# Windows of 100 nodes instead of 50 in the edge-count stage of a graph layer, with the loop's register arithmetic written as expressions

## The chip, the cores and the metric

The kernel is one program on one core of a Trainium2 chip. The metric is the device time of one execution in microseconds, the median of several runs; lower is better. The trace is one further profiled execution. Engines are called by their names in the profile: PE is the matrix engine (PEld its weight loads), DVE the vector engine, ACT the scalar engine, POOL and SP the other two. A name with a q behind it (DVEq, PEldq) is the instruction sequencer of that engine.

## The reference

The reference is two layers of a graph transformer on 1250 nodes with 768 features, with mixture-of-experts layers between them. The stage that matters here serves both graph layers. They work on a list of 20,000 edges, sorted by destination:

```python
src = randint(..., (20000,), 0, 1250)
dst = (1250 * uniform(..., (20000,)) ** 2.0).astype(int32)
_o = argsort(dst, stable=True); src = src[_o]; dst = dst[_o]
# first layer (12 heads), attention over the edges into each node
e = leaky_relu(a1[src] + a2[dst], negative_slope=0.2)
w = exp(e - m[dst]);  alpha = w / segment_sum(w, dst)[dst]
agg = segment_sum(alpha[:, :, None] * ft[src], dst)
# second layer, normalised sum over the edges into each node
out = segment_sum(h[src] * norm[:, None], dst)
```

Because the destination is the square of a uniform number, low nodes have many more edges than high ones. Both layers use the edges only through how often each pair (source, destination) occurs. The kernel therefore first makes the matrix AT of edge counts, 1250 sources by 1250 destinations, and then works with dense matrices.

## The kernel before, in words

Each engine has its own program, and semaphores order them. The stage that builds AT lies between the projection of the first layer's linear attention (L686) and the first layer's edge attention (L1760 on DVE, L914 and L923 on PE).

The 20,000 edges lie in 160 tiles (ET) of 125 (T) edges, one edge per partition. A source is split into its rest `s % 125` and its block `s // 125` (NT = 10 blocks). ES holds for each edge that rest, and a key `10 * dst + block`. A window is a stretch of WD = 50 destinations, so it has KW = 500 keys; there are NW = 25 windows. For one edge tile, DVE builds two one-hot matrices: OHS, 125 edges x 128 source rests (L1708), and OHK, 125 edges x KW keys of the window (L1710). PE multiplies them (L830) into the PSUM bank of the window, a tile of 128 x 500 in fp32, and adds over the tiles of the window. Then a small product with zeros (L841) signals `acc_done`, and ACT copies the bank into AT (L1243), 50 destinations at once.

Which tiles touch which window depends on the data. An earlier part finds it on the chip (`span`, `table`), and DVE and PE read the table into registers (L1652, L763), one entry for each window. Tiles are taken in turns of SLOTS = 3: a window of n turns runs a loop of n rounds, with three tiles in each, and at least 2 turns for a window. There are three buffers of OHS and OHK, one for each slot. DVE waits with `oh_free` until PE has used a slot's buffers in the turn before; PE waits with `oh_ready` for both one-hots of a slot. The loops are real loops on the engines. The wait values and the tile numbers are register values: `formed_r`, `tile_r` and `done_r` are held in registers and stepped by a constant once a turn; `table` packs the turns and the first tile of a window in one number, `turns * 1024 + tile`, whose high part is used directly as the end of the loop, which steps by 1024.

The windows use the PSUM banks in rotation: bank `w % WB` with WB = 4, so PE waits for the copy of window w - 4 before window w. In the first 20 windows, PE also does one round of other work ahead of its first tile: `turn_round(w)` (L817), six products of 128 x 128 that form half of a block's features F, into banks 6 and 7; ACT empties it in six small copies (`empty_round`, L1234) before it waits for `acc_done` of the window. So PE's order in a window is: round, tiles, zeros; ACT's order is: round, copy of the window. DVE's is: tiles only. When all windows are copied (`at_ready`), DVE goes on to edge attention at L1760.

Of the kernel before, what the change touches and what calls it, by code (L numbers as in the profile page):

```python
# [9 lines left out]
ALU = mybir.AluOpType  # L10
ACT = mybir.ActivationFunctionType
# [3 lines left out]
N = 1250  # L15
NT, T = 10, 125
# [25 lines left out]
LOWEST = -3e38  # L42
ROUND_P = float(3 << 29)
MAGIC = float(3 << 22)
WD = 50
NW = N // WD
KW = WD * NT
WB = 4
SLOTS = 3
TURNS = -(-ET // SLOTS)  # L50
TBITS = 1024
ETP = TURNS * SLOTS
WSLOTS = 6
DEN_AT = {3: (1, 3), 7: (5, 7), 9: (9,)}
RSLOTS = 3
# [91 lines left out]
def graph_transformer(nc, xn_d, y_d, x, src, dst, gW, gWT, gWresT, attnT, w0, wp0, bp0, rwT, rb, ewT, eb,  # L147
# [511 lines left out]
    def _(pe):  # L659
# [158 lines left out]
                                        start=True, stop=True)  # L818
            last.then_inc(tr_filled, 1)

        formed_r = nc.tensor.alloc_register("formed_r")
        nc.tensor.reg_mov(formed_r, 0)
        for w in range(NW):
            ps = PS[:, w % WB, 0:KW]

            def counted(first):
                formed = nc.tensor.snap(formed_r, min_val=0, max_val=2 * SLOTS * TURNS * NW)
                for k in range(SLOTS):
                    pe.wait_ge(oh_ready, formed + 2 * k + 2)
                    nc.tensor.matmul(ps, OHS[:, k, :], OHK[:, k, :], start=(first and k == 0), stop=True,  # L830
                                     skip_group_check=True).then_inc(oh_free, 1)
                nc.tensor.reg_alu(formed_r, formed_r, 2 * SLOTS, ALU.add)

            if w < len(TRR):
                turn_round(w)
            if w >= WB:
                pe.wait_ge(at_ready, w - WB + 1)
            counted(True)
            with nc.tensor.Fori(1, turns_of[w]):
                counted(False)  # L840
            nc.tensor.matmul(ps[:, 0:16], zeros, zeros[:, 0:16], start=False, stop=True,  # L841
                             skip_group_check=True).then_inc(acc_done, 1)


# [320 lines left out]
    def _(act):  # L1165
# [71 lines left out]
        act.wait_ge(iota_done, 1)  # L1237
        nc.scalar.activation(F[:, :, :, D:D + 1], P2.unsqueeze(3), ACT.Copy).then_inc(f_ready, 1)
        for w in range(NW):
            if w < len(TRR):  # L1240
                empty_round(w)
            act.wait_ge(acc_done, w + 1)
            nc.scalar.activation(AT[:, :, w * WD:(w + 1) * WD], PS[0:T, w % WB, 0:KW].rearrange("p (d s) -> p s d", s=NT),  # L1243
                                 ACT.Copy).then_inc(at_ready, 1)

        def keep_rows(L, t):

# [204 lines left out]
    def _(dve):  # L1452
# [74 lines left out]
        for t in range(NT):  # L1527
# [47 lines left out]
            if t == 3:  # L1575
                ps = full(J.at["rng"])
                V.tensor_copy(span[:, 0:2, :].rearrange("p a b -> p (a b)"), ps[0:1, 0:2 * NW]).then_inc(dve_emptied, 1)
                V.drain()
                V.tensor_tensor(span[:, 3, :], span[:, 0, :], span[:, 1, :], ALU.add)
                V.tensor_scalar(span[:, 2, :], span[:, 0, :], -1.0, float(ET), ALU.mult, ALU.add)  # L1580
                V.drain()


                V.tensor_scalar(span[:, 3, :], span[:, 3, :], float(-ET), float(SLOTS + 1), ALU.add, ALU.max)
                V.drain()
                V.tensor_scalar(span[:, 7, :], span[:, 3, :], 1.0 / SLOTS, 0.5 - 0.5 / SLOTS, ALU.mult, ALU.add)
                V.drain()
                V.tensor_scalar(span[:, 6, :], span[:, 7, :], MAGIC, None, ALU.add)
                V.drain()
                V.tensor_scalar(span[:, 3, :], span[:, 6, :], -MAGIC, None, ALU.add)  # L1590
                V.drain()
                V.tensor_scalar(span[:, 6, :], span[:, 3, :], float(-SLOTS), float(ETP), ALU.mult, ALU.add)
                V.drain()
                V.tensor_tensor(span[:, 2, :], span[:, 2, :], span[:, 6, :], ALU.min)
                V.drain()
                V.scalar_tensor_tensor(out=span[:, 4, :], in0=span[:, 3, :], scalar=float(TBITS), in1=span[:, 2, :], op0=ALU.mult,
                                       op1=ALU.add)
                V.drain()
                V.tensor_copy(table, span[:, 2:5, :])
                V.drain().then_inc(table_ready, 1)  # L1600

                ps = full(J.at["attn_vec"])
                V.tensor_copy(vv, ps[:, 0:2 * H]).then_inc(dve_emptied, 1)
                V.drain()
                vzf = vz.rearrange("p a b -> p (a b)")
                step = AR + 2
                for side in range(2):
                    for r in range(2):
                        o = side * 32 + r
                        V.tensor_copy(vzf[r * D:(r + 1) * D, o:o + 5 * step + 1:step],  # L1610
                                      vv[r * D:(r + 1) * D, side * H + r:side * H + r + H - 1:2])
                V.drain().then_inc(vz_ready, 1)
# [29 lines left out]
        for r in range(18):  # L1642
# [6 lines left out]
            V.scalar_tensor_tensor(out=QT[:, r // 3, o:o + n], in0=ps[:, 0:n], scalar=0.0, in1=TQ[:, r % 4 // 2, r % 2, 0:n],  # L1649
                                   op0=ALU.max, op1=ALU.add).then_inc(dve_emptied, 1)  # L1650
            for w in range(r, NW, 18):
                window[w] = nc.vector.value_load(table[0:1, 2, w:w + 1], min_val=2 * TBITS, max_val=(TURNS + 1) * TBITS - 1)  # L1652
        V.drain()

        def normal_rows(t):
# [35 lines left out]

        V.memset(zeros, 0.0)
        V.drain().then_inc(iota_done, 1)
        tile_r, end_r, done_r = (nc.vector.alloc_register(r) for r in ("tile_r", "end_r", "done_r"))
        nc.vector.reg_mov(done_r, 0)
        for w in range(NW):
            nc.vector.reg_alu(tile_r, window[w], TBITS - 1, ALU.bitwise_and)
            nc.vector.reg_alu(end_r, window[w], (1 << 20) - TBITS, ALU.bitwise_and)
            if w == 0:
                nc.vector.engine_nop().then_inc(oh_free, SLOTS)  # L1700
            with nc.vector.Fori(0, nc.vector.snap(end_r, min_val=2 * TBITS, max_val=TURNS * TBITS), TBITS):
                done = nc.vector.snap(done_r, min_val=0, max_val=SLOTS * TURNS * NW)
                tile = nc.s_assert_within(nc.vector.snap(tile_r, min_val=0, max_val=TBITS - 1), 0, ETP - SLOTS,
                                          skip_runtime_bounds_check_because=
                                          "a window's first tile is at most ETP less the tiles of its turns")
                for k in range(SLOTS):
                    dve.wait_ge(oh_free, done + k + 1)
                    V.tensor_scalar(OHS[:, k, :], io128, ES[:, 0, bass.ds(tile + k, 1)], None,  # L1708
                                    ALU.is_equal).then_inc(oh_ready, 1)
                    V.tensor_scalar(OHK[:, k, :], iok, ES[:, 1, bass.ds(tile + k, 1)], -float(KW * w), ALU.subtract,  # L1710
                                    ALU.is_equal).then_inc(oh_ready, 1)
                nc.vector.reg_alu(tile_r, tile_r, SLOTS, ALU.add)
                nc.vector.reg_alu(done_r, done_r, SLOTS, ALU.add)

        dve.wait_ge(at_ready, NW)
        dve.wait_ge(tr_emptied, len(TRR))

        def denominators(u):
# [396 lines left out]
```

## Time and profile before

| | us |
|---|---|
| median of 3 runs | 1937.4 (1933.66 to 1938.2) |
| the profiled execution, its own time | 1933.66 |
| its span in the profile | 1931.8 |
| PE busy in the span | 1793.4 (93%) |
| DVE busy in the span | 720.4 (37%) |
| ACT busy in the span | 391.6 (20%) |

The span runs from the first to the last recorded instruction. Busy time counts an instruction from its start to its end, so overlapping matrix products and their tails are in it. The line of a group (L1710) is the line of the kernel that issued it. In a view in order of time, the bracket at the end of a row says how long the engine stood idle before that instruction, and what ended the idle time.

### The profile page before, as it was taken

The page shows a single profiled execution, that of the slowest core. Times are in us where ns is not written, and L with a number is a line of the kernel's source. Part 1 is how long each engine was busy: PE and PEld are TensorE (multiplying, and loading weights), DVE is VectorE, ACT ScalarE, POOL GpSimd, SP SyncE. Part 2 cuts the span into 40 slices and gives each one's busy share as a digit, 9 for nine tenths or more (in the row PEclk, how much of TensorE's full clock was granted, in tenths as well). Part 3 has the DMA queues.
Part 4 walks back from the last instruction along what each step waited for, and adds up shares of the span by engine and source line. Part 5 has one row for each costly group of instructions (what it writes and reads, how often), then busy time and mean ns, then how long its engine had stood idle before and what let it go on. Part 6 is the DMA issues. An engine that isn't in the chain of part 4 may idle for free.

```text
span 1931.8 us, 24018 instructions
## 1 busy us (share of the span) xinstructions
PE 1793.4 (93%) x7984; PEld 1091.3 (56%) x7985; DVE 720.4 (37%) x1790; ACT 391.6 (20%) x1030; POOL 130.2 (7%) x170
## 2 busy tenths in 40 slices
PE   7999999988999986899988999999999999599995
PEld 4556566433333344566657855555588579465563
DVE  4211322498988887211116211151111124522121
ACT  2341220043112222111013321000211211222121
POOL 0000000000000000111124000000000000022221
PEclk9999999999999998899998999999999999799898
DMA  6003100000001013355546101010010022545575
GB/s 191 1 1 118 57 0 1 31 1 1 32 32 45 30 38 147 131 191 189 191 148 175 39 27 49 0 49 1 1 49 1 0 82 87 210 125 138 163 190 134
DMA packets 53755, 149.56 MB, mean 77 GB/s; under 512 B 9394, under 2 KB 20038, under 8 KB 53157
## 3 DMA queue, kind: packets, MB, share of 16 engines
q1 hardware_dynamic: 34101, 88.97, 13.2%
q0 software_dynamic: 12032, 37.59, 7.7%
q10 hardware_dynamic: 7536, 21.85, 3.2%
q8 instruction: 54, 0.88, 0.2%
q14 instruction: 32, 0.26, 0.0%
HBM read 117.92 MB, written 37.83 MB: 81 GB/s over the span
## 4 chain that ended last, share of the span: by engine, by line
PE 80%; DVE 10%; DMA 4%; issue 3%; DVEq 2%; ACT 0%; POOL 0%; ACTq 0%; SPq 0%; POOLq 0%
PE PS L686 24%; PE PS L1005 10%; PE PS L696 8%; PE PS L1115 5%; PE PS L1135 4%; PE PS L759 4%; PE PS L1087 4%; DVE WRA L1760 4%; PE PS L1073 4%; PE PS L1046 4%; PE PS L914 2%; DMA WS<-in_fW 2%; PE PS L923 2%; PE PS L830 2%; DVE WRB L1760 2%
## 5 line engine op out<-in xcount | busy, mean ns | idle before, releaser
L686 PE MATMUL PS<-WS,XT 128*125 128x384 f32 x960 | 312.4, 487 | 1.4 <-issue 1.4
L686 PEld LDWEIGHTS PS<-WS,XT 128*125 128x125 f32 x960 | 179.9, 188 | 128.9 <-issue 2.6
L1005 PE MATMUL PS<-WS,XGT 128*128 x600 | 199.6, 490 | 0.0
L1005 PEld LDWEIGHTS PS<-WS,XGT 128*128 128x128 f32 x600 | 113.1, 192 | 74.5 <-issue 2.2
L696 PE MATMUL PS<-XT,WS 128*128 128x416 f32 (+1 forms) x432 | 151.2, 512 | 0.0
L1760 DVE SCALAR_TENSOR_TENSOR WRA<-RB,U,AT 125x500 f32<-125x500 f32 (+1 forms) x240 | 140.0, 646 | 3.9 <-ACT AT L1243 1.1
L1894 DVE TENSOR_TENSOR YS<-PS,EBB 128x768 f32<-128x768 f32 x48 | 46.0, 957 | 246.1 <-PE PS L1005 191.5
L696 PEld LDWEIGHTS PS<-XT,WS 128*128 128x128 f32 x432 | 81.6, 189 | 69.2 <-issue 69.2
L1115 PE MATMUL PS<-WS,XGT 128*128 x288 | 104.5, 516 | 10.3 <-DMA WS<-in_fW 9.2
L914 PE MATMUL PS<-WRA,F 125*64 125x500 f32 (+1 forms) x480 | 100.9, 539 | 10.7 <-DVE WRA L1760 10.1
L579 POOL DMA_INDIRECT XG<-xn_rows,IDX x53 | 52.1, 983 | 759.4 <-DVEq L1855 642.8
L1135 PE MATMUL PS<-WS,HT 128*128 x276 | 92.9, 486 | 1.5 <-DVE YS L1894 1.5
L1316 ACT ACTIVATE XGT<-PS 128x384 f32<-128x384 f32 x102 | 44.5, 488 | 227.8 <-DVE YS L1894 176.4
L830 PE MATMUL PS<-OHK,OHS 125*128 125x500 bf16 x207 | 75.7, 383 | 13.4 <-DVE OHK L1710 5.8
L1115 PEld LDWEIGHTS PS<-WS,XGT 128*128 128x128 f32 x288 | 56.5, 203 | 46.9 <-issue 17.7
L1046 PE MATMUL PS<-XT,WS 128*128 128x250 f32 x360 | 78.9, 380 | 0.6 <-issue 0.6
L686 PE MATMUL PS<-WS,QT 128*125 128x384 f32 x240 | 78.9, 486 | 0.0
L686 PE MATMUL PS<-WS,QK 128*125 128x384 f32 x240 | 77.6, 486 | 0.0
L1393 ACT ACTIVATE HF<-PS,DT 125x384 f32<-125x384 f32 x40 | 23.2, 581 | 263.0 <-PE PS L686 263.0
L759 PE MATMUL PS<-XT,WS 128*128 128x416 f32 (+1 forms) x216 | 76.1, 513 | 0.0
L1087 PE MATMUL PS<-HH,AT 125*125 125x384 f32 x400 | 73.6, 344 | 1.9 <-DVE HH L1981 1.9
L1046 PEld LDWEIGHTS PS<-XT,WS 128*128 128x128 f32 x360 | 69.1, 193 | 9.3 <-issue 1.0
(310 smaller groups left out, 2051.1 us busy)
## 6 DMA issues: line engine op xcount, KB each, us to landing
WS<-in_ewT SPq DMA_DIRECT2D x8, 2304.0 KB, 10.6
WS<-in_fW SPq DMA_DIRECT2D x16, 1152.0 KB, 8.3
WS<-in_w SPq DMA_DIRECT2D x5, 2304.0 KB, 10.3
expert_rows<-YS ACTq DMA_DIRECT2D x25, 384.0 KB, 2.3
xn_rows<-XN ACTq DMA_DIRECT2D x20, 336.0 KB
RB<-expert_rows SPq DMA_DIRECT2D x12, 488.3 KB
WS<-in_wp SPq DMA_DIRECT2D x2, 2304.0 KB, 11.9
WS<-in_W SPq DMA_DIRECT2D x2, 2304.0 KB, 8.1
```

Source lines behind the costliest of these rows:

```text
L686: last = nc.tensor.matmul(ps[0:T, 0:HC], lhsT[:, k, t * T:(t + 1) * T], w[:, k, b * HC:(b + 1) * HC], start=(k == 0), stop=(k == KC - 1))
L696: last = nc.tensor.matmul(ps[:, 0:n], w[:, k, q * P:(q + 1) * P], rhs[:, k, o:o + n], start=(k == 0), stop=(k == KC - 1))
L759: last = nc.tensor.matmul(ps[:, 0:n], w[:, k, q * P:(q + 1) * P], XT[:, k, o:o + n], start=(k == 0), stop=(k == KC - 1))
L830: nc.tensor.matmul(ps, OHS[:, k, :], OHK[:, k, :], start=(first and k == 0), stop=True, skip_group_check=True).then_inc(oh_free, 1)
L914: last = nc.tensor.matmul(num[j * D:(j + 1) * D], F[:, s, 2 * p + j, 0:D], WR[k % WSLOTS][:, j, 0:n], start=(s == 0), stop=(s == NT - 1), ...
L1005: last = nc.tensor.matmul(PS[:, 4 + 2 * a + b, 0:HC], XGT[:, a, k, :], WS[:, bass.ds(slot, 1), k * C + b * HC:k * C + (b + 1) * HC].rearra ...
L1046: last = nc.tensor.matmul(ps[:, 0:n], w[:, k, q * P:(q + 1) * P], XT[:, k, o:o + n], start=(k == 0), stop=(k == KC - 1))
L1073: last = nc.tensor.matmul(ps[:, 0:n], HH[:, v, s, q * P:(q + 1) * P], AT[:, s, o:o + n], start=(s + v == 0), stop=(s == NT - 1 and v == 1))
L1087: last = nc.tensor.matmul(ps[0:T, 0:HC], AT[:, s, t * T:(t + 1) * T], HH[:, v, s, b * HC:(b + 1) * HC], start=(s + v == 0), stop=(s == NT ...
L1115: last = nc.tensor.matmul(PS[:, 2 + a, 0:FH], XGT[:, a, k, :], WS[:, bass.ds(slot, 1), k * FH:(k + 1) * FH].rearrange("p a b -> p (a b)"), ...
L1135: last = nc.tensor.matmul(PS[:, 5 + b, 0:HC], HT[:, k, :], WS[:, bass.ds(slot, 1), o:o + HC].rearrange("p a b -> p (a b)"), start=(k == 0) ...
L1760: V.scalar_tensor_tensor(out=WR[k % WSLOTS][:, j, 0:nt * T], in0=RBS[u % RSLOTS][:, j, 0:nt * T], scalar=U[:, s, h:h + 1], in1=AT[:, s, t0 ...
```

## The change

The window is 100 destinations wide instead of 50 (WD), and there are 13 windows (NW), of which the last covers only 50 real nodes. A window has KW = 1000 keys. That is more than one PSUM bank holds, so a window takes two neighbouring banks with 500 keys each; WB = 3 windows rotate over banks 0 to 5. For each tile, DVE builds one OHS of 128 and one OHK of 1000 columns, and PE makes two products with the same OHS, one for each half of OHK. ACT copies each half of a window by itself (`HW` = 50 destinations), the second half of the last window left out. The rounds of L817 are placed two at a time in the first ten windows (`FT_AT`) instead of one at a time in the first twenty.

The registers change too. The table packs `turns * 256 + tile`; the loops step by 1, and the wait values and tile numbers are expressions of the loop's register (`u * SLOTS + k + 1`, `t0 + j * SLOTS + k`) instead of registers that are stepped.

```diff
-WD = 50
-NW = N // WD
+WD = 100
+NW = -(-N // WD)
 KW = WD * NT
-WB = 4
+WB = 3
+HW = WD // 2
-TBITS = 1024
+FT_AT = {t: t for t in range(NT)}
@@ tensor
-        formed_r = nc.tensor.alloc_register("formed_r")
-        nc.tensor.reg_mov(formed_r, 0)
         for w in range(NW):
-            ps = PS[:, w % WB, 0:KW]
-
-            def counted(first):
-                formed = nc.tensor.snap(formed_r, min_val=0, max_val=2 * SLOTS * TURNS * NW)
+            n = turns_of[w]
+            done_before = nc.tensor.snap(done_before + turns_of[w - 1]) if w else 0
+            ps = [PS[:, 2 * (w % WB) + b, 0:KW // 2] for b in range(2)]
+
+            def counted(u, first):
                 for k in range(SLOTS):
-                    pe.wait_ge(oh_ready, formed + 2 * k + 2)
-                    nc.tensor.matmul(ps, OHS[:, k, :], OHK[:, k, :], start=(first and k == 0), stop=True,
-                                     skip_group_check=True).then_inc(oh_free, 1)
-                nc.tensor.reg_alu(formed_r, formed_r, 2 * SLOTS, ALU.add)
-
-            if w < len(TRR):
-                turn_round(w)
+                    pe.wait_ge(oh_ready, u * (2 * SLOTS) + 2 * k + 2)
+                    for b in range(2):
+                        last = nc.tensor.matmul(ps[b], OHS[:, k, :], OHK[:, k, b * (KW // 2):(b + 1) * (KW // 2)],
+                                                start=(first and k == 0), stop=True, skip_group_check=True)
+                    last.then_inc(oh_free, 1)
+
+            if w in FT_AT:
+                for q in range(2):
+                    turn_round(2 * FT_AT[w] + q)
             if w >= WB:
-                pe.wait_ge(at_ready, w - WB + 1)
-            counted(True)
-            with nc.tensor.Fori(1, turns_of[w]):
-                counted(False)
-            nc.tensor.matmul(ps[:, 0:16], zeros, zeros[:, 0:16], start=False, stop=True,
+                pe.wait_ge(at_ready, 2 * (w - WB + 1))
+            counted(done_before, True)
+            with nc.tensor.Fori(1, n) as j:
+                counted(done_before + j, False)
+            nc.tensor.matmul(ps[1][:, 0:16], zeros, zeros[:, 0:16], start=False, stop=True,
                              skip_group_check=True).then_inc(acc_done, 1)
@@ scalar
         for w in range(NW):
-            if w < len(TRR):
-                empty_round(w)
+            if w in FT_AT:
+                for q in range(2):
+                    empty_round(2 * FT_AT[w] + q)
             act.wait_ge(acc_done, w + 1)
-            nc.scalar.activation(AT[:, :, w * WD:(w + 1) * WD], PS[0:T, w % WB, 0:KW].rearrange("p (d s) -> p s d", s=NT),
-                                 ACT.Copy).then_inc(at_ready, 1)
+            for b in range(2):
+                o = w * WD + b * HW
+                if o < N:
+                    nc.scalar.activation(AT[:, :, o:o + HW], PS[0:T, 2 * (w % WB) + b, 0:KW // 2].rearrange(
+                        "p (d s) -> p s d", s=NT), ACT.Copy).then_inc(at_ready, 1)
@@ vector
-                V.scalar_tensor_tensor(out=span[:, 4, :], in0=span[:, 3, :], scalar=float(TBITS), in1=span[:, 2, :], op0=ALU.mult,
+                V.scalar_tensor_tensor(out=span[:, 4, :], in0=span[:, 3, :], scalar=256.0, in1=span[:, 2, :], op0=ALU.mult,
-                window[w] = nc.vector.value_load(table[0:1, 2, w:w + 1], min_val=2 * TBITS, max_val=(TURNS + 1) * TBITS - 1)
+                window[w] = nc.vector.value_load(table[0:1, 2, w:w + 1], min_val=2 * 256, max_val=TURNS * 256 + 255)
-        tile_r, end_r, done_r = (nc.vector.alloc_register(r) for r in ("tile_r", "end_r", "done_r"))
-        nc.vector.reg_mov(done_r, 0)
         for w in range(NW):
-            nc.vector.reg_alu(tile_r, window[w], TBITS - 1, ALU.bitwise_and)
-            nc.vector.reg_alu(end_r, window[w], (1 << 20) - TBITS, ALU.bitwise_and)
+            done_before = nc.vector.snap(done_before + n) if w else 0
+            t0, n = nc.vector.snap(window[w] & 255), nc.vector.snap(window[w] >> 8)
             if w == 0:
                 nc.vector.engine_nop().then_inc(oh_free, SLOTS)
-            with nc.vector.Fori(0, nc.vector.snap(end_r, min_val=2 * TBITS, max_val=TURNS * TBITS), TBITS):
-                done = nc.vector.snap(done_r, min_val=0, max_val=SLOTS * TURNS * NW)
-                tile = nc.s_assert_within(nc.vector.snap(tile_r, min_val=0, max_val=TBITS - 1), 0, ETP - SLOTS,
+            with nc.vector.Fori(0, n) as j:
+                u = done_before + j
+                tile = nc.s_assert_within(t0 + j * SLOTS, 0, ETP - SLOTS, skip_runtime_bounds_check_because=
                 for k in range(SLOTS):
-                    dve.wait_ge(oh_free, done + k + 1)
+                    dve.wait_ge(oh_free, u * SLOTS + k + 1)
                     V.tensor_scalar(OHS[:, k, :], io128, ES[:, 0, bass.ds(tile + k, 1)], None,
                                     ALU.is_equal).then_inc(oh_ready, 1)
                     V.tensor_scalar(OHK[:, k, :], iok, ES[:, 1, bass.ds(tile + k, 1)], -float(KW * w), ALU.subtract,
                                     ALU.is_equal).then_inc(oh_ready, 1)
-                nc.vector.reg_alu(tile_r, tile_r, SLOTS, ALU.add)
-                nc.vector.reg_alu(done_r, done_r, SLOTS, ALU.add)
-
-        dve.wait_ge(at_ready, NW)
+        dve.wait_ge(at_ready, N // HW)
```

## Rows read from the trace of the kernel before

**Rows 1.** The page: the span.

```profile
span 1931.8 us, 24018 instructions
```

**Rows 2.** Stage in stretches: us; busy (count) PE, PEld, DVE, ACT, POOL; clock, DMA.

```profile
387.42:418.00 30.58, 26.67 (x106) 10.09 (x105) 28.54 (x127) 11.55 (x42) 0.00 (x0) 1.00 0.00 1
...
sum 101.79, PE 87.69 PEld 33.34 DVE 93.54 ACT 41.45 POOL 0.00; mean PE 21.92 PEld 8.33 DVE 23.39 ACT 10.36 POOL 0.00
```

**Rows 3.** Waits of the stage, 371 to 474.2 us: total us, times, longest.

```profile
PEld PS L830 <- DVE OHK L1710: 62.6, 172, 1.0
```

**Rows 4.** Instruction groups of the stage: busy us, mean ns, idle before.

```profile
L830 PE MATMUL PS<-OHK,OHS 125*128 125x500 bf16 x207 | 75.7, 383 | 13.4 <-DVE OHK L1710 5.8 <-ACT AT L1243 0.7
L1710 DVE TENSOR_SCALAR OHK<-iok,ES 125x500 bf16<-125x500 f16 x207 | 71.3, 344 | 0.1
L1708 DVE TENSOR_SCALAR OHS<-io,ES 125x128 bf16<-125x128 bf16 x207 | 51.7, 250 | 7.8 <-PE PS L830 6.1 <-DVEq L1700 0.8 <-issue 0.3
```

**Rows 5.** DVE in order of time (start us, us): turns and a window's end.

```profile
406.53 0.25 DVE L1708 TENSOR_SCALAR OHS<-io,ES 125x128 bf16<-125x128 bf16 x1
406.70 0.34 DVE L1710 TENSOR_SCALAR OHK<-iok,ES 125x500 bf16<-125x500 f16 x1
406.96 0.25 DVE L1708 TENSOR_SCALAR OHS<-io,ES 125x128 bf16<-125x128 bf16 x1
...
407.89 0.25 DVE L1708 TENSOR_SCALAR OHS<-io,ES 125x128 bf16<-125x128 bf16 x1
...
408.90 0.34 DVE L1710 TENSOR_SCALAR OHK<-iok,ES 125x500 bf16<-125x500 f16 x1
409.42 0.25 DVE L1708 TENSOR_SCALAR OHS<-io,ES 125x128 bf16<-125x128 bf16 x1 [0.18 <-PE PS L830]
...
427.12 0.25 DVE L1708 TENSOR_SCALAR OHS<-io,ES 125x128 bf16<-125x128 bf16 x1 [0.57 <-PE PS L830]
```

**Rows 6.** DVE's sequencer by source line: ns min/median/max, first and last start.

```profile
L1708 DVEq FUSED_REGOPS  x207: 53/57/66, 372.2 to 472.2; - x104
L1710 DVEq FUSED_REGOPS  x207: 57/57/77, 372.4 to 472.4; - x104
...
L1707 DVEq ALU_OP  x138: 40/40/45, 372.5 to 472.1; - x138
...
L1701 DVEq COMPARE_BRANCH  x69: 50/56/73, 373.3 to 472.6; - x69
```

**Rows 7.** PEld and PE in order of time, from one window into the next.

```profile
399.90 0.10 PEld L830 LDWEIGHTS PS<-OHK,OHS 125*128 125x128 bf16 x1 [0.33 <-DVE OHK L1710]
...
400.13 0.74 PEld L817 LDWEIGHTS PS<-WBD,XT 128*125 128x125 f32 x6
400.79 0.10 PEld L830 LDWEIGHTS PS<-OHK,OHS 125*128 125x128 bf16 x1
...
400.90 0.59 PE L830 MATMUL PS<-OHK,OHS 125*128 125x500 bf16 x2
```

**Rows 8.** In order of time: a window's first products, the DVE build they free.

```profile
388.29 0.93 PE L830 MATMUL PS<-OHK,OHS 125*128 125x500 bf16 x3
...
388.82 0.26 DVE L1708 TENSOR_SCALAR OHS<-io,ES 125x128 bf16<-125x128 bf16 x1
```

**Rows 9.** ACT in order of time: a round emptied, and a window's copy.

```profile
410.50 1.34 ACT L1234 ACTIVATE F<-PS,P 125x64 f32<-125x64 f32 x6
...
414.03 0.59 ACT L1243 ACTIVATE AT<-PS 125x500 fp32r<-125x500 f32 x1 [2.20 <-PE PS L841]
```

**Rows 10.** The start of the execution, in order of time: the key constant, the input.

```profile
2.23 0.54 POOL L562 IOTA iok_i<- 125x500 int32 x1
...
7.94 1.02 DVE L1493 BATCH_NORM_STATS2 stats<-X 125x6 f32<-125x384 f32 x2 [1.06 <-DMA X<-in_x]
```

**Rows 11.** Just after the stage, PE at a lower clock, in order of time.

```profile
475.66 6.04 PE L914 MATMUL PS<-WRA,F 125*64 125x500 f32 x16 [2.22 <-DVE WRA L1760]
```

**Rows 12.** A stretch just after the stage; columns as in rows 2.

```profile
474.00:484.00 10.00, 8.34 (x36) 2.45 (x38) 9.14 (x14) 0.09 (x1) 0.00 (x0) 0.67 0.01 2
```

More of the change, by code:

```diff
@@ L1693, in _ @@
         V.drain().then_inc(iota_done, 1)
-        tile_r, end_r, done_r = (nc.vector.alloc_register(r) for r in ("tile_r", "end_r", "done_r"))
-        nc.vector.reg_mov(done_r, 0)
         for w in range(NW):
-            nc.vector.reg_alu(tile_r, window[w], TBITS - 1, ALU.bitwise_and)
-            nc.vector.reg_alu(end_r, window[w], (1 << 20) - TBITS, ALU.bitwise_and)
+            done_before = nc.vector.snap(done_before + n) if w else 0
+            t0, n = nc.vector.snap(window[w] & 255), nc.vector.snap(window[w] >> 8)
             if w == 0:
                 nc.vector.engine_nop().then_inc(oh_free, SLOTS)
-            with nc.vector.Fori(0, nc.vector.snap(end_r, min_val=2 * TBITS, max_val=TURNS * TBITS), TBITS):
-                done = nc.vector.snap(done_r, min_val=0, max_val=SLOTS * TURNS * NW)
-                tile = nc.s_assert_within(nc.vector.snap(tile_r, min_val=0, max_val=TBITS - 1), 0, ETP - SLOTS,
-                                          skip_runtime_bounds_check_because=
+            with nc.vector.Fori(0, n) as j:
+                u = done_before + j
+                tile = nc.s_assert_within(t0 + j * SLOTS, 0, ETP - SLOTS, skip_runtime_bounds_check_because=
                                           "a window's first tile is at most ETP less the tiles of its turns")
                 for k in range(SLOTS):
-                    dve.wait_ge(oh_free, done + k + 1)
+                    dve.wait_ge(oh_free, u * SLOTS + k + 1)
                     V.tensor_scalar(OHS[:, k, :], io128, ES[:, 0, bass.ds(tile + k, 1)], None,
```

## The prediction

> **What bounds the kernel now.** I read the page first: the program spans 1931.8 us [rows 1]. Then I cut out the stage that the change touches, from the first one-hot of DVE at 372.33 us to the first instruction of edge attention at 474.12 us: 101.8 us, in which DVE is busy 93.5 and PE 87.7 us, at a granted clock of 1.00, which is 2.4 GHz [rows 2]. PE's busy time has the tail of each product in it, so the waits decide. PE's weight load waited 172 times for DVE's OHK, 62.6 us in all [rows 3], while DVE's one-hots stood idle for 7.8 us in all [rows 4]. So the stage goes at the pace of DVE and its sequencer.
>
> Order of time shows that pace [rows 5]. From an OHS to its OHK 0.17 us pass, and from an OHK to the next OHS 0.26 us: a slot costs 0.43, or 0.42 on average. Three slots would be 1.27 us, but a turn takes 1.36 (406.53 to 407.89; the commonest value over the stage is 1.35). The other 0.08 us is the turn-around of the loop: DVE's sequencer computes wait values, addresses and the branch, some 0.04 to 0.06 us for each piece [rows 6] with the issue of six instructions between. At the end of a window, 0.52 us pass from OHK to OHS instead of 0.34: 0.18 more.
>
> The number of turns follows from the data. Counting tiles from the destinations that the reference draws, with the kernel's rule (tiles touched, divided by 3 and rounded up, at least 2), the 25 windows take 11, 5, 4, five times 3, and seventeen times 2 turns: 69. The trace has 207 products, 3 x 69 [rows 4]. The stage adds up: 69 x 1.35 = 93.2; 24 window ends x 0.18 = 4.3; the first turn after a round of L817 is 0.05 longer, 20 times, 1.0; four windows have a longer gap in the sequencer's branch, as the one before 427.12 [rows 5], together some 2.3; and 1.1 us from the last turn to L1760. Sum 101.9 against 101.8.
>
> **Turns.** The same rule with 13 windows of 100 gives 16, 7, 6, 5, 4, 4, 3, 4, 3, 3, 3, 3, 2: 63 turns, 189 tiles in place of 207. Only 18 builds go away, because most edges lie in the low windows, where the turns were full anyway; the minimum of 2 turns, with room for 6 tiles where 4 to 6 are touched, wasted little.
>
> **Price of a build.** OHK gets 1000 columns. The two one-hots are the same operation on 16-bit data with 128 and 500 columns, and take 250 and 344 ns [rows 4]: 94 / 372 = 0.253 ns per column; their spacings of 0.17 and 0.26 us [rows 5] give the same slope. 500 columns more cost 0.126 us. A slot on DVE then takes 0.42 + 0.13 = 0.55, three 1.65 us. The whole turn was 1.35, partly bound by the sequencer; now the engine has 0.30 us more in which the sequencer can hide. Its expressions have a product and a sum more for each wait and each address than the stepped registers. Fused register operations cost 57 ns where single ones cost 40 [rows 6]; with some 20 ns more for each of the nine, the sequencer's 1.35 us a turn becomes about 1.5, below 1.65. I take 1.68 for a turn; bounds are 1.65 (all of it hidden) and 2.3 (each of the nine also takes an operation of its own, 9 x 0.09 = 0.8 us, on 1.5). 63 x 1.68 = 105.8 us, bounds 104.0 and 145.
>
> **Products.** PE makes two of 500 columns per tile. Two in a row last 0.59 us where one lasts 0.383 [rows 7, 4]: 0.21 apart. A pair keeps PE for 0.42 us, less than DVE's 0.55, so DVE stays the bound and PE's doubled work is covered; without that cover it would be 189 x 0.21 = 40 us. The Trainium skill, TensorE: Matmul & The Clock Gate, section "Back-to-back issue gap", gives about 131 ns a matmul as the sustained spacing for 512 columns; the trace shows 0.21 us for 500. By its figure, an estimate, a pair would be done 0.16 us earlier, and the sum below about 1.5 us smaller.
>
> **Two rounds of L817 in one place.** This is the term that one does not see in the counts. A round keeps PE 0.66 us (400.13 to 400.79), and from the last tile's weight load to the next window's first it takes 0.89 us in all [rows 7]. That is hidden now: DVE can build three slots ahead, 1.35 us, before it needs a slot back, and the first turn loses only 0.05 us. After the change there are two rounds and one more product: 0.89 + 0.66 + 0.21 = 1.76 us. Count from the end E of the last OHK of a window. PE's load follows 0.05 us later, the next window's first load at E + 1.81, its first product 0.11 later, the pair's second ends at 1.92 + 0.21 + 0.38 = E + 2.51, and DVE's build starts 0.15 us behind that (388.29 + 0.38 to 388.82) [rows 8]: E + 2.66. Unhindered, DVE would start this window about E + 0.08 and its second turn 1.68 later, E + 1.75. It stands 0.9 us, in nine windows (in the first, PE starts its rounds ahead of DVE): 9 x 0.9 = 8.2 us. Lower bound 0.5 us each, if DVE is itself later than I count; upper 1.0.
>
> **Window ends and copies.** 12 ends instead of 24, each 0.16: 1.9 us. The longer gaps come with the unrolled code of the windows, 4 in 25, so 2 in 13: 1.2 us. ACT's work in a window becomes 2 x 1.34 + 2 x 0.59 = 3.9 us [rows 9], under the 5.9 of the shortest window that has rounds; the wait for banks of three windows ago costs nothing. Behind the last turn: PE's second product, 0.21, and a longer last build make 1.1 into 1.4.
>
> **What lies elsewhere.** The constant for OHK is twice as wide. POOL's IOTA of 500 took 0.54 us and DVE's first statistics stood idle for 1.06 us until the input had come [rows 10]; twice the IOTA, and the copy after it, use about 0.7 of it. Cost nothing; 0.7 us if the input were early. Twelve register loads less on PE and DVE lie inside L759's stretch of the projection, where PE had work without a gap: nothing, and at most 0.3 us. The clock after the stage is low in parts (0.67 over 474 to 484 us [rows 12]); that may fall elsewhere, some 3 us either way.
>
> **Sum.** 105.8 + 8.2 + 1.9 + 1.2 + 1.4 = 118.5 us against 101.8: 16.7 us more. The profiled execution took 1933.66 us by itself and would take 1950; the median of the runs shown is 3.7 us above that execution, so I predict 1954 us for the median. With 104.0 + 4.5 + 3 the stage takes 111.5, which is 10 us more; with 112 for the turns and 9 for the stands, 25 us more. With the 3 us by which the runs shown differ, the likeliest case's own range is 1944 to 1965.
>
> **Rivals.**
>
> *The register arithmetic becomes the bound.* If the expressions are not fused, or are computed again for each use, the sequencer, which already sets the turn today [rows 5, 6], needs more than 1.68. At 2.0 us a turn the stage is 20 us longer than in my sum (63 x 0.32), at 2.3 us 39 us: 1968 to 1995. For it speaks that every wait and address now depends on a product; against it that the engine gives 0.30 us of cover in each turn. In it the stands at the rounds shrink, as DVE comes later. 16 in 100.
>
> *The doubled build is cheap, and the stage is not slower.* The place is the turn: at T us a turn, the stage takes 63 T + 12.7 with my stands, so the change breaks even at T = 1.41, and at 1.54 if the double rounds cost nothing. It needs OHK at 1000 columns to cost at most 0.05 to 0.09 us more. Against it stands the slope of 0.253 ns per column. If nothing stood and the turn were 1.45, the time would be 96 us in the stage and 1932 for the median. 3 in 100; another 4 in 100 for a loss so small that it is within the measurement (0.3% is 5.8 us here, about what a measurement of this kernel can tell from no change), with the clock after the stage helping.
>
> *PE's clock halves in the stage.* The placing of products in short bursts with idle gaps, on changing banks, would take the clock down. Just after the stage the clock is at its lower level of 1.2 GHz for a part of the time, and 16 products of 500 columns take 6.04 us, 0.38 each [rows 11, 12]. A pair would take 0.75, a turn 2.26, the stage about 148 us, 46 more, 2000 us. Against it: the clock stays at 1.00 in the present stage [rows 2], where PE has half as many products in nearly the same time. 1 in 100. The Trainium skill, TensorE: Matmul & The Clock Gate, section "A second HAM failure mode: psum-queue depth-cycling", tells of this case; no row of the stage shows it.
>
> My forecast has 76 in 100. The range 1943 to 1976 holds it and the nearer half of the first rival. Faster by over 0.3%: 2 in 100; within 0.3%: 5; slower: 93.
>
> **What would show it.** 189 builds of OHK and 378 products of L830; OHK near 470 ns; turns of 1.65 to 1.7 us inside a window; in the windows with rounds, an idle time of about 0.9 us before the first OHS of the second turn, released by PE; products of a pair 0.21 us apart; a clock of 1.00. Wrong would be: a turn clearly above 1.7 with DVE idle in front of OHS and no PE wait (the sequencer), or an OHK below 400 ns (the slope). The part of the sum that I trust least is the sequencer's share.

## The result: 1.6% slower

| | before | after |
|---|---|---|
| median of 4 runs, us | 1937.8 (1933.66 to 1943.97) | 1970.98 (1967.33 to 1977.0) |
| ratio | | 1.0163, 95% interval 1.0135 to 1.019 |
| span of the profiled execution, us | 1931.8 | 1961.1 |
| the stage, first one-hot to L1760 (after: L1762), us | 101.8 | 131.5 |
| from there to the last DVE instruction of L1760 (after: L1762), us | 275.5 | 276.2 |

The 13 runs of after on record lie between 1962.27 and 1977.0 us.

The direction is as forecast and the time lies in the stated range, but the loss is near double the size that was forecast: 29.7 us in the stage instead of 16.7. The median lies above the likeliest case's own range (1944 to 1965) and in the band of the first rival, the register arithmetic (1968 to 1995). The rest of the program holds nothing of it: the spans differ by 29.3 us.

The first fence is the stage of after in four stretches, columns as in [rows 2]; the second are its waits and groups, which answer to [rows 3, 4].

```profile
372.52:399.36 26.84, 26.79 (x106) 6.39 (x105) 26.71 (x96) 2.68 (x12) 0.00 (x0) 1.00 0.16 56
399.36:434.66 35.30, 33.57 (x148) 11.07 (x149) 31.30 (x108) 10.88 (x42) 0.00 (x0) 1.00 0.00 0
434.66:475.03 40.37, 36.07 (x177) 14.62 (x178) 31.45 (x108) 18.25 (x70) 0.00 (x0) 1.00 0.00 1
475.03:503.10 28.07, 20.57 (x83) 6.15 (x82) 19.24 (x66) 6.83 (x20) 0.00 (x0) 0.94 0.00 0
```

```profile
PEld PS L831 <- DVE OHK L1713: 84.6, 160, 1.6
DVE OHS L1711 <- PE PS L831: 20.1, 31, 1.3
...
L831 PE MATMUL PS<-OHK,OHS 125*128 125x500 bf16 x378 | 104.9, 384 | 13.6 <-DVE OHK L1713 12.8
L1713 DVE TENSOR_SCALAR OHK<-iok,ES 125x1000 bf16<-125x1000 f16 x189 | 90.2, 477 | 0.0
L1711 DVE TENSOR_SCALAR OHS<-io,ES 125x128 bf16<-125x128 bf16 x189 | 47.7, 252 | 22.0 <-PE PS L831 20.1 <-DVEq L1704 0.6
```

189 builds and 378 products, as counted. OHK takes 477 ns (forecast 470), and DVE is busy almost throughout the first window (26.7 of 26.8 us). But in the last stretch it is busy for 19.2 of 28.1 us. DVE's idle time ahead of its OHS builds is 22.0 us instead of 7.8, and the turns get longer along the stage. Order of time on DVE shows how. First the second window's beginning with its two rounds, then two turns of the eleventh window, which has no round.

```profile
399.36 0.26 DVE L1711 TENSOR_SCALAR OHS<-io,ES 125x128 bf16<-125x128 bf16 x1
...
399.73 1.39 PEld L818 LDWEIGHTS PS<-WBD,XT 128*125 128x125 f32 x12
...
400.63 0.47 DVE L1713 TENSOR_SCALAR OHK<-iok,ES 125x1000 bf16<-125x1000 f16 x1
...
401.04 1.06 PEld L831 LDWEIGHTS PS<-OHK,OHS 125*128 125x128 bf16 x6
...
402.05 0.25 DVE L1711 TENSOR_SCALAR OHS<-io,ES 125x128 bf16<-125x128 bf16 x1 [0.94 <-PE PS L831]
```

```profile
483.42 0.26 DVE L1711 TENSOR_SCALAR OHS<-io,ES 125x128 bf16<-125x128 bf16 x1
483.59 0.48 DVE L1713 TENSOR_SCALAR OHK<-iok,ES 125x1000 bf16<-125x1000 f16 x1
484.83 0.26 DVE L1711 TENSOR_SCALAR OHS<-io,ES 125x128 bf16<-125x128 bf16 x1 [0.77 <-PE PS L831]
```

In the first fence the last of the first turn's three OHK starts at 400.63. PE's two rounds occupy its weight loads from 399.73 until the tiles' loads begin at 401.04, and DVE stands idle for 0.94 us before the second turn: the stand (idle wait) that was forecast. In the second fence an OHK is followed by the next turn's OHS only 1.24 us later, against 0.39 inside a turn. The view names PE as releaser, but PE's second product for that slot started at 483.24 and took 0.38 us, so it had ended 1.2 us before. The time is in DVE's sequencer, whose rows by source line follow, the first two from the first window (372.5 to 399.3 us), the others from the eleventh (482.3 to 489.8); columns as in [rows 6].

```profile
L1705 DVEq FUSED_REGOPS  x32: 63/76/234, 373.4 to 398.8; - x32
L1710 DVEq ALU_OP  x32: 40/42/45, 372.7 to 398.0; - x32
```

```profile
L1705 DVEq FUSED_REGOPS  x6: 76/189/302, 483.2 to 488.5; - x6
L1710 DVEq FUSED_REGOPS  x9: 59/270/289, 483.8 to 489.4; - x9
```

L1710 is the wait for `oh_free`. In the first window it costs two single operations a turn, of 40 ns. In the eleventh it costs three fused ones more, up to 289 ns, and the loop's own line L1705 has one of 302. Added up for one turn, the fused operations of these two lines take 0.15 us in the first window and 0.99 us in the eleventh, 0.84 more; the mean turn grew from 1.67 to 2.51, also 0.84. The mean turns after the first of each window, by window, are 1.67, 1.77, 1.82, 1.88, 1.95, 2.19, 2.19, 2.24, 2.34, 2.44, 2.51, 2.92 us (the first twelve; a longer gap of the sequencer is in some). Each window makes the next one's turns on average 0.08 us longer.

### The profile page after: what moved, and what is told of

The parts are those of the page before. It is cut to its first block, busy times and chain, and to the rows that moved or that the text cites. A ratio compares the mean times of both kernels' runs of the same rounds, so it can differ in the third digit from the quotient of the medians.

```text
span 1961.1 us, 24153 instructions
## 1 busy us (share of the span) xinstructions
PE 1823.8 (93%) x8143; PEld 1094.9 (56%) x8144; DVE 736.0 (38%) x1754; ACT 389.3 (20%) x1030; POOL 130.9 (7%) x170
## 4 chain that ended last, share of the span: by engine, by line
PE 81%; DVE 9%; DMA 3%; DVEq 3%; issue 2%; ACT 0%; POOL 0%; ACTq 0%; SPq 0%; POOLq 0%
PE PS L687 24%; PE PS L1007 10%; PE PS L697 8%; PE PS L1117 5%; PE PS L1137 4%; PE PS L1048 4%; PE PS L760 4%; PE PS L1089 4%; DVE WRA L1762 4%; PE PS L1075 4%; PE PS L831 3%; PE PS L916 2%; PE PS L925 2%; PE PS L984 2%; DVE WRB L1762 2%
## 5 line engine op out<-in xcount | busy, mean ns | idle before, releaser
L1762 DVE SCALAR_TENSOR_TENSOR WRA<-RB,U,AT 125x500 f32<-125x500 f32 (+1 forms) x240 | 140.1, 648 | 4.6 <-PE PS L925 2.0
L697 PEld LDWEIGHTS PS<-XT,WS 128*128 128x128 f32 x432 | 81.6, 189 | 69.2 <-issue 69.2
L831 PE MATMUL PS<-OHK,OHS 125*128 125x500 bf16 x378 | 104.9, 384 | 13.6 <-DVE OHK L1713 12.8
L916 PE MATMUL PS<-WRA,F 125*64 125x500 f32 (+1 forms) x480 | 101.8, 542 | 10.4 <-DVE WRA L1762 9.8
L1713 DVE TENSOR_SCALAR OHK<-iok,ES 125x1000 bf16<-125x1000 f16 x189 | 90.2, 477 | 0.0
L831 PEld LDWEIGHTS PS<-OHK,OHS 125*128 125x128 bf16 x378 | 24.4, 98 | 89.7 <-DVE OHK L1713 84.6
```

Source lines behind the costliest of these rows:

```text
L697: last = nc.tensor.matmul(ps[:, 0:n], w[:, k, q * P:(q + 1) * P], rhs[:, k, o:o + n], start=(k == 0), stop=(k == KC - 1))
L831: last = nc.tensor.matmul(ps[b], OHS[:, k, :], OHK[:, k, b * (KW // 2):(b + 1) * (KW // 2)], start=(first and k == 0), stop=True, skip_gro ...
L916: last = nc.tensor.matmul(num[j * D:(j + 1) * D], F[:, s, 2 * p + j, 0:D], WR[k % WSLOTS][:, j, 0:n], start=(s == 0), stop=(s == NT - 1), ...
L1762: V.scalar_tensor_tensor(out=WR[k % WSLOTS][:, j, 0:nt * T], in0=RBS[u % RSLOTS][:, j, 0:nt * T], scalar=U[:, s, h:h + 1], in1=AT[:, s, t0 ...
```

## The experiments

Each is a change to one of the two kernels or to an experiment named with it. The cuts of code show the lines that matter; "..." marks what is left out. The turn lengths and the stage are from the trace of each, the ratios from runs against the kernel before on the same chip. The runs of one kernel scatter by up to 1%, so an effect of a few microseconds is read from the stage.

### Stepped registers in windows of 100

The base is after. The registers go back to those of the kernel before on both engines, the table's packing with them.

```diff
...
+        formed_r = nc.tensor.alloc_register("formed_r")
...
-                    pe.wait_ge(oh_ready, u * (2 * SLOTS) + 2 * k + 2)
+                    pe.wait_ge(oh_ready, formed + 2 * k + 2)
...
-                u = done_before + j
-                tile = nc.s_assert_within(t0 + j * SLOTS, 0, ETP - SLOTS, skip_runtime_bounds_check_because=
+                done = nc.vector.snap(done_r, min_val=0, max_val=SLOTS * TURNS * NW)
+                tile = nc.s_assert_within(nc.vector.snap(tile_r, min_val=0, max_val=TBITS - 1), 0, ETP - SLOTS,
...
-                    dve.wait_ge(oh_free, u * SLOTS + k + 1)
+                    dve.wait_ge(oh_free, done + k + 1)
...
+                nc.vector.reg_alu(tile_r, tile_r, SLOTS, ALU.add)
+                nc.vector.reg_alu(done_r, done_r, SLOTS, ALU.add)
```

> The changed kernel with windows of 100, but with the stepped registers of the kernel before on PE and DVE. Theory A (the count of turns before a window is an expression that holds all earlier windows and is evaluated again in every turn; this makes turns grow from 1.66 to 2.5 us with the window's number): every turn inside a window takes 1.65 to 1.70 us, the stage about 119 us instead of 131.5, and the whole is 17 us slower than before (ratio 1.009). Theory B (each turn pays a fixed price for the products in its expressions): the same here as A. Rival C (the growth comes from the windows themselves: two banks, two products, two copies): turns still grow to 2.5 us, the stage stays near 131 us, the whole 29 us slower (1.015).

Measured: 1955.74 us (4 runs), ratio 1.0101, interval 1.0049 to 1.0153. Turns inside a window are 1.66 us in every window; the first turn of windows 1 to 9 (counted from 0, as `w` in the code) is 2.66; the stage takes 116.0 us. Order of time on DVE at the end of the twelfth window, to be compared with the row at 484.83 above:

```profile
482.65 0.47 DVE L1719 TENSOR_SCALAR OHK<-iok,ES 125x1000 bf16<-125x1000 f16 x1
483.04 0.25 DVE L1717 TENSOR_SCALAR OHS<-io,ES 125x128 bf16<-125x128 bf16 x1
483.20 0.47 DVE L1719 TENSOR_SCALAR OHK<-iok,ES 125x1000 bf16<-125x1000 f16 x1
483.66 0.25 DVE L1717 TENSOR_SCALAR OHS<-io,ES 125x128 bf16<-125x128 bf16 x1
```

Even over a window's end, where the last row opens the thirteenth window, only 0.46 us pass from OHK to OHS. The growth is gone with the expressions, and rival C with it. This kernel has the builds, products, stands and ends of the forecast's sum without the expressions, and its stage is 2.5 us under that sum.

### The same expressions in windows of 50

The base is the kernel before; its loops on PE and DVE and its table get the expressions of after. DVE's part of it:

```diff
...
-                done = nc.vector.snap(done_r, min_val=0, max_val=SLOTS * TURNS * NW)
+                u = done_before + j
...
-                    dve.wait_ge(oh_free, done + k + 1)
+                    dve.wait_ge(oh_free, u * SLOTS + k + 1)
```

> The kernel before with windows of 50 and one round of L817 per window, but with the expressions of the changed kernel. Theory A: turns grow with the window's number through all 25 windows, by some 0.09 us a window, from 1.5 to above 3 us; the stage takes some 165 us instead of 102, the whole is 50 to 80 us slower (ratio 1.026 to 1.04). Theory B: each turn costs a fixed 0.15 to 0.3 us more, 10 to 20 us in all. If the width matters and not the expressions: the time of the kernel before.

Measured: 2012.0 us (4 runs), ratio 1.0374, interval 1.0321 to 1.0427; the stage takes 170.0 us. Turns are 1.48 us in the first window, 2.2 in the seventh, 2.9 in the fifteenth and 3.8 in the last. The first window, where no earlier window is counted, shows the fixed price of the expressions: 1.48 instead of 1.35. The expressions alone, without any change of width, cost more than the whole change, because there are 25 windows for them to grow over. PE's granted clock fell too as its products came further apart (stretches of the stage; the number behind the POOL column is the clock):

```profile
373.00:440.00 67.00, 52.85 (x170) 20.45 (x168) 48.82 (x216) 16.83 (x63) 0.00 (x0) 0.85 0.06 23
440.00:470.00 30.00, 20.65 (x75) 10.50 (x75) 15.42 (x68) 10.21 (x36) 0.00 (x0) 0.81 0.00 1
470.00:500.00 30.00, 20.32 (x62) 9.67 (x62) 13.26 (x59) 9.40 (x35) 0.00 (x0) 0.61 0.00 1
500.00:543.10 43.10, 18.48 (x48) 5.16 (x46) 16.29 (x72) 5.08 (x13) 0.00 (x0) 0.50 0.00 0
```

### DVE's count of turns in a register, all else as in after

```diff
...
-            done_before = nc.vector.snap(done_before + n) if w else 0
...
-                u = done_before + j
+                u = nc.vector.snap(done_r, min_val=0, max_val=TURNS * NW)
...
+                nc.vector.reg_alu(done_r, done_r, 1, ALU.add)
```

> The changed kernel with all its expressions, but DVE's count of finished turns is held in one register that is stepped by 1 in each turn; the wait value is still three times that plus a constant, the tile still start plus three times the loop's register. Theory A: the growth is gone, turns 1.65 to 1.75 us in all windows, the stage 119 to 122 us. Theory B (products in the expressions are the cost): turns stay at 2.0 us or more on average, the stage 127 us or more. Rival C: turns still grow to 2.5 us.

Measured: 1955.77 us (4 runs), ratio 1.011, interval 1.0053 to 1.0167; the stage takes 119.4 us. Turns take 1.66 to 1.75 us with few exceptions in all windows, and the first turns with two rounds 2.84 to 2.89, but for one of 2.69. So of the 15.5 us by which after's stage exceeds that of the stepped kernel, 12.0 go with the one running count on DVE, and the other expressions (products, `t0 + j * SLOTS + k`) have at most 3.4. PE's own running count is still there, and nothing grows with it. Of the 3.4, about 0.8 are longer gaps of the sequencer that fall in other places, and 1.7 are paid at the nine stands: once its wait for PE has ended, DVE's sequencer still works for 0.26 us before the build starts (403.02 to 403.28 us in the second window), and for 0.10 in wide_stepped (401.54 to 401.65), since the tile's address now needs a fused operation of 135 ns. Theory A, the running count, holds; theory B, the fixed price, has the smaller part.

### The second round behind the first turn

The base is wide_stepped.

```diff
...
             if w in FT_AT:
-                for q in range(2):
-                    turn_round(2 * FT_AT[w] + q)
+                turn_round(2 * FT_AT[w])
...
             counted(True)
+            if w in FT_AT:
+                turn_round(2 * FT_AT[w] + 1)
```

> As wide_stepped, but of the two rounds of L817 in a window the second stands behind the window's first turn of PE instead of ahead of it. If the double round is what holds DVE for 0.9 us at the second turn, that stand goes to 0.1 us or less in nine windows, and this kernel is about 8 us faster than wide_stepped (stage 111, ratio to before 1.005). If the stand has another cause (the two halves of a window, ACT's copies), it stays and the two kernels take the same time.

Measured: 1952.81 us (7 runs), ratio 1.0071, interval 1.0029 to 1.0112; the stage takes 112.9 us, 3.1 less than wide_stepped. The stand did not vanish, it split: windows 1 to 9 have a first turn of 2.01 us and a second of 1.93 in place of 2.66 and 1.66. One round alone costs 0.35 us in a window of 100 destinations, where it costs 0.05 in one of 50. PE also has a second product to make at each tile, and the forecast's own count with one round instead of two gives 0.25 (1.10 + 0.05 + 0.11 + 0.21 + 0.38 + 0.15 = 2.00 us behind the last OHK, against 1.75). That the round is the cause of the stand is confirmed; the remedy was worth less than half of what I expected.

### Two rounds at a time in windows of 50

The base is the kernel before, as for the next three.

```diff
...
-            if w < len(TRR):
-                turn_round(w)
+            if w < NT:
+                for q in range(2):
+                    turn_round(2 * w + q)
```

> The kernel before, with the rounds of L817 two at a time in the first ten windows and none later, all else as before. If PE's second round can't be hidden: the first turn of windows 1 to 9 takes about 0.66 us more (2.05 us), the later windows' first turns 0.05 less, the stage about 5.5 us more (107). If DVE's lead of three slots hides it: no change.

Measured (one run and its profile): first turns of windows 1 to 9 are 2.05 us, with the two exceptions 1.92 and 2.10; the stage takes 106.4 us, 4.6 more. The placing of the rounds costs this by itself, without any change of width.

### A wide build, half of it used

DVE writes the 500 keys of a tile twice, 1000 columns in one instruction, and PE uses the first 500.

```diff
...
-                    V.tensor_scalar(OHK[:, k, :], iok, ES[:, 1, bass.ds(tile + k, 1)], -float(KW * w), ALU.subtract,
+                    V.tensor_scalar(OHK[:, k, :].rearrange("p (b n) -> p b n", b=2),
+                                    iok.unsqueeze(1).to_broadcast([T, 2, KW]), ES[:, 1, bass.ds(tile + k, 1)], -float(KW * w), ALU.subtract,
```

> The kernel before, windows of 50, but DVE writes 1000 columns of OHK for each tile (the 500 keys twice, read with step 0 over the halves) and PE uses the first 500. By the slope of 0.253 ns per column OHK takes 0.47 us, a turn 1.65 us inside a window, the stage 69 x 0.30 = 21 us more, about 122. If a wider build were nearly free, the stage would stay below 105.

Measured (one run and its profile): the groups of the stage,

```profile
L1711 DVE TENSOR_SCALAR OHK<-iok,ES 125x1000 bf16<-125x1000 f16 x207 | 97.6, 472 | 0.0
L1709 DVE TENSOR_SCALAR OHS<-io,ES 125x128 bf16<-125x128 bf16 x207 | 51.0, 246 | 4.3 <-PE PS L831 3.2 <-DVEq L1701 0.8 <-issue 0.2
```

turns 1.66 us, the stage 120.2, 18.4 more. It is less than the 21 expected because the window's end is free now: 1.66 in most windows there too, where it was 1.53 against 1.35. The longer engine time hides the sequencer's 0.18. PE's clock was at half in parts here too (0.79 over the first 58 us of the stage) and three first turns of windows with a round, in or beside stretches of half clock, took 2.72, 2.39 and 2.79.

### Each product twice

The second product goes into spare banks, and three windows rotate instead of four.

```diff
...
-                    nc.tensor.matmul(ps, OHS[:, k, :], OHK[:, k, :], start=(first and k == 0), stop=True,
-                                     skip_group_check=True).then_inc(oh_free, 1)
+                    for p in (ps, spare):
+                        last = nc.tensor.matmul(p, OHS[:, k, :], OHK[:, k, :], start=(first and k == 0), stop=True,
+                                                skip_group_check=True)
+                    last.then_inc(oh_free, 1)
```

> The kernel before, but PE makes each product of a tile twice, the second into spare banks (3 windows rotate instead of 4). If PE's second product is covered by DVE inside a window and shows only where PE comes late, at the first turn of the windows with a round of L817: turns stay at 1.35 us, 20 first turns take 0.2 us more, the stage about 106. If nothing covers it: 207 x 0.21 = 43 us more. If all of it is covered: the stage of before, 102.

Measured (one run and its profile): the stage takes 111.0 us, 9.2 more, about twice what I expected. Turns in the first window take 1.41 instead of 1.35, and in windows with a round the first takes 1.67 to 1.81 and the last 1.53 to 1.68. A pair keeps PE for 0.43 us (first products at 376.75 and 377.18), and DVE's slot is 0.42: PE is no longer the faster of the two and never catches up after a round. The wait that shows it is DVE's for the third slot: its sequencer stands there for 0.06 us in each turn of the first window, until PE's pair of the turn before has ended. With 1000 columns, where DVE needs 0.55, PE does catch up (the turn behind the stand is 1.66 in wide_stepped). So the cover that the forecast gave the second product is real in windows of 100, and just missing in windows of 50.

### One semaphore for each slot

If DVE's sequencer sets the turn of the kernel before, fewer operations in it make the turn shorter. This edit to the kernel before takes two operations a turn away.

```diff
...
-                                     skip_group_check=True).then_inc(oh_free, 1)
+                                     skip_group_check=True).then_inc(slot_free[k], 1)
...
-                    dve.wait_ge(oh_free, done + k + 1)
+                    dve.wait_ge(slot_free[k], done)
...
-                nc.vector.reg_alu(done_r, done_r, SLOTS, ALU.add)
+                nc.vector.reg_alu(done_r, done_r, 1, ALU.add)
```

> The kernel before, with one semaphore for each slot's buffers (slot_free[k]) instead of one for all (oh_free). The wait value is then the number of turns for all three slots, so two register operations of DVE's sequencer, 0.09 us each with their issue, leave every turn. If the sequencer sets the turn of 1.35 us and the engine needs 1.27: turns inside a window fall to 1.27 us, the stage from 101.8 to about 96, the whole is 5 to 7 us faster (ratio 0.997). If the turn is set by the round trip to PE and back, or by the engine itself, turns stay at 1.35 us and the time stays.

Measured: 1932.68 us (12 runs), ratio 0.996, interval 0.9936 to 0.9985. Turns in a window are 1.27 and 1.31 us in alternation instead of 1.35, so the sequencer did set the turn. The stage takes 98.7 us: 3.1 less, not 6. Most first turns with a round rose from 1.39 to between 1.43 and 1.55: DVE now gets to the wait earlier, and PE's round stands in front of it.

### And the round between the tiles

The base is narrow_slot_semaphores. A round is three products in the program (the trace has six records for it, and the description of the kernel counts these); one goes behind each tile of the first turn.

```diff
...
-            if w < len(TRR):
-                turn_round(w)
+            between = turn_round(w) if w < len(TRR) else iter(())
...
+                    if first:
+                        next(between, None)
```

> narrow_slot_semaphores with one more edit: the three products of a window's round of L817 no longer stand in a row ahead of its first tile, but one behind each of the three tiles of its first turn. PE has about 0.2 us idle behind each tile there, and one of the three takes 0.22. If the first turns of 1.43 to 1.55 us in windows 1 to 19 are PE's round in front, they fall to about 1.3 us, and the stage from 98.7 to about 95 us: 6 to 7 us faster than before in all (ratio 0.996 to 0.994). If these turns have another cause (the sequencer's work at the window's start), nothing changes against narrow_slot_semaphores.

Measured: 1932.0 us (6 runs), ratio 0.9934, interval 0.9907 to 0.996. All first turns but those with a longer gap of the sequencer are 1.27 or 1.28 us, the stage takes 96.7 us. This is the shortest stage of the study, 5.1 us under that of the kernel before and not the 6 to 7 expected, since windows of two turns now end with 1.52. The whole gained more than that, 11.6 us between the medians and at least 7.7 by the interval; what the stage does not hold of it was not found. By the whole time this version and the one before it can't be told apart, as their intervals overlap.

## Why the prediction was right, and where it was not

The time fell in the range, but partly by luck: the range had been drawn to hold the nearer half of the first rival, and the measured time is there. The prediction's own sign for being wrong came too, a turn clearly above 1.7 us with DVE idle in front of OHS and no wait for PE that was real, though the view names one.

*Turns and builds.* 63 turns and 189 builds, as counted.

*Price of a build.* OHK 477 ns, a slot 0.55, a turn bound by the engine 1.66 us (forecast 1.65 to 1.68). The slope from two widths carried to a third, and narrow_wide_build shows it in the kernel before. By that term alone the change could not win: 63 x 1.66 is 104.6 us, more than the whole stage before.

*Products.* The two of a pair start 0.21 to 0.22 us apart, and they are hidden in every turn of wide_stepped but the first ones behind rounds, as forecast. The 131 ns a matmul of the Trainium skill, TensorE: Matmul & The Clock Gate, section "Back-to-back issue gap", did not appear, and in narrow_double_product PE fell behind a slot of 0.42 us, which it would not with pairs of 0.26.

*Double rounds.* Forecast 0.9 us in nine windows. The trace has 1.0 (2.66 against 1.66), and narrow_paired_rounds confirms the cause. In after they shrink from 1.0 us in window 1 to 0.5 in window 5 and 0 to 0.2 in the later ones, since the sequencer is late there itself.

*Window ends.* Forecast 0.16 each, measured 0.06, as the engine's longer turn hides more. Against the sum of 118.5, the 116.0 of wide_stepped has 1.2 us less in the turns (1.66, not 1.68), 1.2 less in the window ends, 1.0 less in long gaps (one of 0.24) and 0.8 more in the stands. The forecast's upper case (112 us of turns, 9 of stands) adds up to 23.7 us more than before, not 25; nothing else rests on it but the upper end of its likeliest range.

*The register arithmetic: the step that failed.* The forecast gave each of nine fused operations "some 20 ns more", so that the sequencer's turn of 1.35 us became about 1.5, and let the engine hide it: 1.68 us a turn for all windows. For the first window that is right: narrow_expressions has 1.48 there, and after 1.66. The step that failed is to take this price as the same in every window. `done_before`, which each window defines by the one before, made DVE's turns 0.08 us longer with each window, up to 2.5 us in the eleventh, past what the engine hides. That was not in the sum at all, and it costs 12.0 us (after 131.5, wide_counter_only 119.4). The other expressions cost at most 3.4 us, half of it at the stands, where the sum had nothing for them. The first rival had the right place, DVE's sequencer, but a constant price for each turn. No row of before could give the price of a sum over 12 windows, as the stage's registers are stepped there by a constant; the code of the change shows the chain, and I did not ask how many terms the expression holds in the last window.

*The clock.* The rival with PE at half clock did not come true in after (1.00 up to 490 us, 0.94 over the whole last stretch). Two experiments had it for longer; they are in the last section. The rival's stage of 148 us left out the stands: by 63 T + 12.7 a turn of 2.26 gives 155.

Not settled: that the fused operations at L1705 and L1710 add up the turns of all earlier windows is read from their length, their growth with the window's number at both widths, and the cure by a register. The compiled operations themselves were not looked at.

## What to carry to other kernels

Before widening a tile to save loop turns, count the turns from the data: here 25 windows to 13 saved 6 turns of 69, and each turn got 0.31 us longer. In a loop with register waits, look at the sequencer as at an engine: carry a count over unrolled loops in a register that is stepped, not in a value that each loop defines by the one before. Work that is put in front of a consumer's tiles is free only up to the producer's lead (two rounds cost 1.0 us a window, one of them 0.05 in windows of 50); in single products between the tiles (narrow_slot_spread) it left the first turns at 1.27 us, the shortest that DVE made.

## What the runs showed of the hardware that was not expected

PE's granted clock fell inside this stage to its lower level of 1.2 GHz for long parts of it in two kernels, in both of which PE stood between its products for longer than in the kernel before. In narrow_expressions it was 0.50 over the last 43 us; from 501.5 us on 36 products are spread over 40 us, three to a turn with 2.4 us or more from the start of a turn's last one to the next turn's first, and each takes 600 ns instead of 384. In narrow_wide_build it was 0.79 over the first 58 us, with one product per 0.55 us. In wide_stepped, with two products per 0.55 us, and in narrow_double_product it was 1.00 over the whole stage. In after it was 1.00 until the turns had grown to 2.5 us, and 0.87 from 490 to 503 us. In narrow_wide_build this cost some 3 us, by three long first turns; in narrow_expressions the cost can't be told from that of the sequencer.
